# One transformer layer, sixteen batches in a pipeline: weights split once and loaded, the input's turns moved among the feed-forward, mask and sine products on GpSimd

## The chip, the cores and the metric

One core of one Trainium2 chip runs the whole program in one launch. The time is device time in microseconds (us). TensorE (PE) multiplies matrices, VectorE (DVE) and ScalarE (ACT) do elementwise work, GpSimd (POOL) does elementwise work and indirect loads, SyncE (SP) issues DMAs. Each engine works through its own list in order; semaphores tie the lists together. A profile comes from one execution, taken by the hardware profiler.

## The reference, cut to what matters

For each of 16 batches of 512 tokens x 512 features, in float32:

```python
x = relu(f + df * dt)                                # a finite-difference step over the 512 x 512 field
h = layernorm(x) * (1 + scale) + shift               # scale, shift from a time embedding
q, k, v = h @ Wq + bq, h @ Wk + bk, h @ Wv + bv      # 16 heads of 32
p = softmax(where(mask, -inf, q @ k.T / sqrt(32) + bias))   # bias: 16 x 512 x 512 per batch
h = h + (p @ v) @ Wo + bo
z = layernorm(h) * g2 + beta2
h = h + gelu2(z @ W1 + b1) @ W2 + b2                 # 2048 wide
u = gelu(h @ down + down_b); u = expert(u)           # 128 wide, one expert per batch
y = layernorm(h + u @ up + up_b) * gamma + beta
out[4i]   = y[4i]   * ct + y[4i+1] * st;  out[4i+1] = y[4i+1] * ct - y[4i]   * st   # and the same
out[4i+2] = y[4i+2] * cp + y[4i+3] * sp;  out[4i+3] = y[4i+3] * cp - y[4i+2] * sp   # with cp, sp
```

## The kernel before, in words

`field_step` does the finite differences for all batches and leaves the result in DRAM (`x1`); `prepare` makes the small constants; `layers` does the rest, and the change lies in it.

**Rounds and slots.** `layers` runs 17 rounds of 64 slots. Round n does the attention of batch n, the feed-forward and the end of batch a = n - 1, and the first steps of batch c = n + 1. Slot s of a round handles one block of attention, 128 queries of one head: PE writes the scores of block t + 3 into the one score bank (L877, the bias is added later; L878 adds the mask), DVE adds the bias and takes the row minimum (L1065, after a one-column copy "fence", L1064), ACT takes the exponential (L699), PE turns the block of slot t (four 128x128 transposes, L886) into the one bank `turned`, ACT copies it out (L707), and after every fourth block PE multiplies by V (L907). After every sixteenth the scales are turned as well (L893), and DVE scales the context out of its bank (`scale_context`, L1084). This report calls a slot light if PE has nothing in it but this.

**What else stands in a slot** is set by a table at the top of the file: `QK_AT` (slots of the q and k projections), `O_AT`, `Z_TURN_AT`, `FF_AT`, `X_TURN_AT`, `Y_TURN_AT`, `V_AT`, `UP_AT` and so on. All five engines walk the same slots, each emitting its part in its own list. Four PSUM banks `sums[0..3]` serve input turns, O, the second feed-forward product, y turns, down, expert, up and V in succession; the bank `proj` serves q, k and the first feed-forward product.

**Weights.** Each product of float32 matrices is three products of halves (hi times hi, hi times lo, lo times hi; L824, 12 matmuls for a unit). A weight unit is a 128x512 piece; there are 48 per batch, 768 in all. For each, every time, SP loads 256 KB into one of two buffers `raw` (L503, L505, L507), ACT rounds it to the hi half (`split_hi`, L691), POOL subtracts for the lo half (`split_lo`, L616). The result lies in a ring `w` of six; ACT waits there both for the raw data and for the release of the ring place, and SP loads the next raw after POOL has finished with the buffer.

**The tail of a round** for batch a and c: slot 47 last feed-forward product and y (`tail`, L1136); 49 the input of batch c is turned (`input_turns`, L842; ACT L733 and DVE L1041 make its halves `xT`); 51 y is turned (L842, ACT L797, DVE L1140), 51 and 52 q and k of batch c; 53 down; 54 expert; 55 and 56 up, with the layernorm statistics on DVE; 53 to 58 V of batch c; 57 normalise on DVE, then gamma (L658) and beta (L660) on POOL; 59 to 62 the mask of batch c as numbers on DVE (L523); 60 to 62 three of the four context pieces (ACT L729, DVE L1088); 63 the rotation on DVE: two sine products (L1168) and four multiply-adds (L1173). Then 5 to 8 O, 10 and 11 the turns of z (DVE makes its low half, L1114, while POOL adds b2 to `res`, L644), 13 first feed-forward product.

## Time and profile before

| what | value |
|---|---|
| median of 3 runs | 4944.82 us (4941.17 to 4945.67) |
| the profiled execution | 4945.61 us, span 4943.8 us, mean granted TensorE clock 0.935 |
| busy in the span | PE 4197.9 us (85%), DVE 2912.8 (59%), ACT 2416.5 (49%), POOL 1550.6 (31%) |
| chain that ended last | PE 58%, DVE 12%, POOL 5%, ACT 4%, issue 4%, DMA 4% |
| moved by DMA | 700 MB, mean 142 GB/s |

The shares are means over the field step (the first 418 us or so), 17 rounds and an end. A round has a stretch in which PE never stops (the feed-forward) and one in which it often does, so the rounds have to be read stretch by stretch. The granted clock is told as a share of 2.4 GHz: 0.50 is 1.2 GHz.

### The profile page before, as it was taken

The page shows a single profiled execution, that of the slowest core. Times are in us where ns is not written, and L with a number is a line of the kernel's source. Part 1 is how long each engine was busy: PE and PEld are TensorE (multiplying, and loading weights), DVE is VectorE, ACT ScalarE, POOL GpSimd, SP SyncE. Part 2 cuts the span into 40 slices and gives each one's busy share as a digit, 9 for nine tenths or more (in the row PEclk, how much of TensorE's full clock was granted, in tenths as well). Part 3 has the DMA queues.
Part 4 walks back from the last instruction along what each step waited for, and adds up shares of the span by engine and source line. Part 5 has one row for each costly group of instructions (what it writes and reads, how often), then busy time and mean ns, then how long its engine had stood idle before and what let it go on. Part 6 is the DMA issues. An engine that isn't in the chain of part 4 may idle for free.

```text
span 4943.8 us, 72563 instructions
## 1 busy us (share of the span) xinstructions
PE 4197.9 (85%) x25315; PEld 3075.7 (62%) x25720; DVE 2912.8 (59%) x6296; ACT 2416.5 (49%) x5064; POOL 1550.6 (31%) x1069
## 2 busy tenths in 40 slices
PE   6994789797988979797988979797978889797977
PEld 3442567575766757575766657575756667575755
DVE  8993455565555555565556555555656555555454
ACT  0002555455555555554555555455555555555542
POOL 0002124233333333233333333333333333333334
PEclk9997899899999989899999989899999989899988
DMA  3224555554545455554545455554545455554521
GB/s 118 103 95 143 168 156 163 143 153 128 162 138 164 132 154 154 143 160 125 163 133 170 135 150 152 147 165 125 161 133 164 135 148 152 151 163 126 146 88 58
DMA packets 530343, 700.26 MB, mean 142 GB/s; under 512 B 45232, under 2 KB 250848, under 8 KB 529984
## 3 DMA queue, kind: packets, MB, share of 16 engines
q1 hardware_dynamic: 521024, 677.76, 47.4%
q10 hardware_dynamic: 8448, 16.78, 0.9%
q8 instruction: 211, 3.46, 0.3%
q14 instruction: 148, 1.21, 0.1%
q0 software_dynamic: 512, 1.05, 0.1%
HBM read 527.20 MB, written 33.62 MB: 113 GB/s over the span
## 4 chain that ended last, share of the span: by engine, by line
PE 58%; DVE 12%; POOL 5%; ACT 4%; issue 4%; another core or an unknown queue 4%; DMA 4%; SPq 1%; POOLq 0%; ACTq 0%; DVEq 0%
PE bank L824 42%; PE bank L886 6%; PE bank L877 4%; PE bank L907 3%; DVE prob L1065 3%; POOL w L616 2%; PE bank L878 2%; POOL tok L658 1%; POOL tok L660 1%; DMA raw<-in_L_cond_W 1%; DVE zT L1114 1%; ACT probT L707 1%; DVE stats L511 1%; DMA stack<-parts 1%
## 5 line engine op out<-in xcount | busy, mean ns | idle before, releaser
L616 POOL TENSOR_TENSOR w<-raw,w 128x512 fp32r<-128x512 f32 x768 | 1031.8, 1348 | 2362.6 <-ACT w L691 2361.4
L707 ACT ACTIVATE probT<-bank 128x512 f32<-128x512 f32 x1024 | 609.8, 595 | 1569.4 <-PE bank L886 1565.5
L886 PE MATMUL bank<-ident,prob 128*128 128x128 f32 x4096 | 646.1, 282 | 303.6 <-ACT probT L707 281.7
L824 PE MATMUL bank<-zT,w 128*128 128x512 f32 x3072 | 828.1, 420 | 29.0 <-issue 28.1
L824 PE MATMUL bank<-w,gparts 128*128 128x512 f32 x3072 | 791.7, 406 | 13.2 <-DVE gparts L1120 13.2
L886 PEld LDWEIGHTS bank<-ident,prob 128*128 128x128 f32 x4096 | 520.7, 146 | 450.9 <-ACT prob L699 288.3
L699 ACT ACTIVATE prob<-prob,low 128x512 f32<-128x512 f32 x1024 | 732.5, 715 | 7.2 <-DVE low L1065 7.0
L824 PEld LDWEIGHTS bank<-zT,w 128*128 128x128 f32 x3072 | 597.1, 196 | 166.3 <-issue 36.9
L1065 DVE CUSTOM_DVE_ANT_0 prob<-bank,prob 128x512 f32<-128x512 f32 x1024 | 697.8, 681 | 0.3 <-issue 0.3
L824 PEld LDWEIGHTS bank<-w,gparts 128*128 128x128 f32 x3072 | 578.7, 189 | 133.8 <-POOL w L616 11.1
L877 PE MATMUL bank<-stack 128*128 128x512 f32 x1024 | 517.7, 506 | 165.7 <-DVE low L1065 148.3
L1064 DVE COPY fence<-scal 128x1 f32<-128x1 f32 x1024 | 154.7, 151 | 844.2 <-remote 558.4
L691 ACT ACTIVATE w<-raw 128x512 fp32r<-128x512 f32 x768 | 474.5, 625 | 338.1 <-DMA raw<-in_L_cond_W 133.0
L824 PE MATMUL bank<-xT,w 128*128 128x512 f32 x1536 | 421.2, 426 | 7.5 <-DVE xT L1041 4.0
L1126 DVE TENSOR_SCALAR gel<-bank,b_col 128x512 f32<-128x512 f32 x256 | 192.1, 751 | 347.3 <-PE bank L824 345.4
L877 PEld LDWEIGHTS bank<-stack 128*128 128x128 f32 x1024 | 199.7, 195 | 273.2 <-DVE low L1065 206.7
L824 PEld LDWEIGHTS bank<-xT,w 128*128 128x128 f32 x1536 | 307.2, 204 | 87.9 <-issue 18.7
L621 POOL TENSOR_TENSOR rstd<-var,minus_half 128x1 f32<-128x1 f32 x192 | 136.7, 713 | 469.8 <-DVE var L515 469.3
L878 PE MATMUL bank<-mask_add,mask_eye 128*128 128x512 bf16 x619 | 253.4, 409 | 0.0
L1129 DVE SCALAR_TENSOR_TENSOR gel<-gel 128x512 f32<-128x512 f32 x256 | 237.2, 927 | 11.7 <-ACT gel L788 11.2
L1120 DVE TENSOR_TENSOR gparts<-gel,gparts 128x512 fp32r<-128x512 f32 x256 | 216.4, 845 | 11.2 <-ACT gparts L793 11.2
L824 PE MATMUL bank<-w,zT 128*128 128x512 f32 x768 | 200.8, 411 | 10.6 <-DVE zT L1088 7.0
(175 smaller groups left out, 5197.6 us busy)
## 6 DMA issues: line engine op xcount, KB each, us to landing
prob<-in_fside_Bx16xSxS SPq DMA_DIRECT2D x512, 512.0 KB, 3.8
stack<-parts SPq DMA_DIRECT2D x1024, 128.0 KB, 3.1
raw<-in_L_cond_W SPq DMA_DIRECT2D x512, 256.0 KB, 2.7
field<-in_x SPq DMA_DIRECT2D x16, 1024.0 KB, 5.4
x<-total ACTq DMA_DIRECT2D x16, 1024.0 KB, 5.9
xin<-x SPq DMA_DIRECT2D x16, 1024.0 KB, 6.8
raw<-in_L_cond_Wq SPq DMA_DIRECT2D x64, 256.0 KB, 3.0
raw<-in_L_cond_Wk SPq DMA_DIRECT2D x64, 256.0 KB, 4.4
```

Source lines behind the costliest of these rows:

```text
L616: pool.tensor_tensor(w[m % RING][:, 1, :], raw[m % RAWS][:], w[m % RING][:, 0, :].bitcast(F32), ALU.subtract).then_inc(w_lo, 1)
L691: act.activation(w[m % RING][:, 0, :], raw[m % RAWS][:], ACT.Copy).then_inc(w_hi, 1)
L699: act.activation(prob[:, m % PROBS, :], prob[:, m % PROBS, :], ACT.Exp, bias=low[:, i:i + 1], scale=-1.0, accum_out=total[:, gg % 2, i:i + ...
L707: act.activation(probT[:, m % TURNED, :], turned[:], ACT.Copy).then_inc(turn_copied, 1)
L824: mm = te.matmul(dst, stat(hs, k), mov(hm, k), start=start and n == 0, stop=stop and n == count - 1)
L877: te.matmul(score[:], stack[:, j, 0, q * P:(q + 1) * P], stack[:, j, 1, :], start=True, stop=False)
L878: te.matmul(score[:], mask_eye[:], mask_add[:, q, :], start=False, stop=True).then_inc(score_full, 1)
L886: mm = te.transpose(turned[:, k * P:(k + 1) * P], prob[:, m % PROBS, k * P:(k + 1) * P], ident[:])
L1065: v.tensor_tensor_reduce(prob[:, m % PROBS, :], score[:], prob[:, m % PROBS, :], -1.0, MIN_START, ALU.add, ALU.min, low[:, i:i + 1]).then_ ...
L1120: v.tensor_tensor(gparts[:, f % 2, 1, :], gel[:, 1, :], gparts[:, f % 2, 0, :].bitcast(F32), ALU.subtract).then_inc(g_lo, 1)
L1126: v.tensor_scalar(gel[:, 1, :], proj[:], col["b1"][:, f:f + 1], 0.5, ALU.add, ALU.mult).then_inc(f_wide, 1)
L1129: v.scalar_tensor_tensor(gel[:, 1, :], gel[:, 0, :], 1.0, gel[:, 1, :], ALU.add, ALU.mult).then_inc(f_gel, 1)
```

## The change

1. **Weights.** Only the 48 units of batch 0 are split (`FRESH`). After each split SP stores both halves, 512 KB, to a DRAM tensor `split_w`; all 720 later units are loaded from there, both halves at once, straight into the ring `w` (`load_split`), as soon as the ring place is released. ACT and POOL have nothing to do with them.
2. **Input turns.** The four turns of batch c's input move from slot 49 to slots 36 to 39, one per slot, and go through the bank `turned` of the attention blocks in place of `sums`; PE turns the slot's block only when DVE has read the bank (`x_lo`).
3. **The table.** Feed-forward: first product at odd slots 11 to 41, second at even slots 14 to 44 (47 before). O at 3 to 6, z turns at 8 and 9. In the tail q at 45, y turns at 46, k at 47, down at 48, expert at 50, V at 50, 52, 54, 56, up at 51 and 53, normalise at 55, context pieces at 57 to 59, rotation at 62. `scale_context` moves on DVE from slot 2 of each 16 to slot 1, the slot in whose end PE makes the product it waits for.
4. **GpSimd.** The mask numbers go from DVE to POOL (slots 49, 53, 57, 61). The sine products go from DVE (two, 128x1024) to POOL (four, 128x512 with stride 4, signs included), right behind beta; DVE's rotation is two multiply-adds of 128x1024 in place of four of 128x512.
5. **The fence** (L1064), one small copy on DVE before each of the 1024 score steps, goes.

```diff
-QK_AT = ((51, 52), (0, 1), (14, 15), (31, 33))
-CTX_SCALE_AT, CTX_LAST_AT, O_AT = 2, 3, 5
-Z_TURN_AT = 10
-FF_AT = 13
+QK_AT = ((45, 47), (0, 2), (16, 18), (30, 32))
+CTX_LAST_AT, O_AT, Z_TURN_AT = 1, 3, 8
+FF1_AT, FF2_AT = 11, 14
...
-Y_AT, X_TURN_AT, Y_TURN_AT = 47, 49, 51
-DOWN_AT, EXPERT_MM_AT, UP_AT = 53, 54, 55
-V_AT = (53, 54, 57, 58)
-NORM_AT, ROTATE_AT = 57, 63
-MASK_AT = (59, 60, 61, 62)
-CTX_AT = 60
-V_BANK = (1, 2, 0, 1)
+Y_AT, Y_TURN_AT, DOWN_AT, EXPERT_MM_AT = 44, 46, 48, 50
+V_AT, UP_AT = (50, 52, 54, 56), (51, 51, 53, 53)
+V_BANK, UP_BANK = (1, 2, 3, 2), (3, 0, 1, 0)
+NORM_AT, ROTATE_AT = 55, 62
+MASK_AT = (49, 53, 57, 61)
+CTX_AT = 57
...
+FRESH = [m for m, (name, _, _) in enumerate(UNITS) if name[1] == 0]
...
+                def load_split(slot):
+
+                    for m in range(RING, len(UNITS)):
+                        if UNITS[m - RING][2] == slot and m not in ORDER:
+                            await_release(sp, m - RING)
+                            kind, _, k = UNITS[m][0]
+                            i = KINDS[kind, k]
+                            sp.wait_ge(w_stored[FRESH[i] % RING], 16 * same_place(FRESH[i], True))
+                            sp.dma_start(w[m % RING][:].rearrange("p h n -> p (h n)").bitcast(F32), split_w[i]).then_inc(w_in[m % RING], 16)
...
+                                for h in range(2):
+                                    sine = scal[:, a, 4 + 2 * h:5 + 2 * h]
+                                    pool.tensor_scalar(crossed[:, :, 2 * h], quads[:, :, 2 * h + 1], sine, None, ALU.mult).then_inc(sined, 1)
+                                    pool.tensor_scalar(crossed[:, :, 2 * h + 1], quads[:, :, 2 * h], sine, -1.0, ALU.mult, ALU.mult).then_inc(sined, 1)
...
+                        if c < B and X_TURN_AT <= s < X_TURN_AT + KB:
+                            te.wait_ge(turn_copied, block_entry(t))
+                            input_turn(c, s - X_TURN_AT)
...
                         if t < BLOCKS:
+                            if c < B and X_TURN_AT <= s < X_TURN_AT + KB:
+                                te.wait_ge(x_lo, KB * c + s - X_TURN_AT + 1)
                             turn_block(t)
...
-                    v.tensor_copy(fence[:, m % 7:m % 7 + 1], scal[:, 0, 0:1])
...
-                        if s % 16 == 2 and 2 < t <= BLOCKS + 2:
+                        if s % 16 == 1 and 1 < t <= BLOCKS + 1:
                             scale_context(t // 16 - 1)
```

**First place: POOL, the end of a batch.** `w<-raw,w` is a split's low half, `rstd<-var` a root, the next three lines up_b or bo added, gamma, beta. Before:

```order
L616 TENSOR_TENSOR w<-raw,w 128x512 x24
L652 TENSOR_TENSOR res<-tok,up_b_row 128x2048
L616 TENSOR_TENSOR w<-raw,w 128x512
L666 TENSOR_TENSOR xin<-xin,bo_row 128x2048
L616 TENSOR_TENSOR w<-raw,w 128x512 x2
L621 TENSOR_TENSOR rstd<-var,minus_half 128x1 x4
L658 TENSOR_TENSOR tok<-tok,gamma_row 128x2048
L660 TENSOR_TENSOR tok<-tok,beta_row 128x2048
L616 TENSOR_TENSOR w<-raw,w 128x512 x6
L621 TENSOR_TENSOR rstd<-var,minus_half 128x1 x4
```

and of the change (L709, L710 the sine products, L551 the mask):

```order
L718 TENSOR_TENSOR xin<-xin,bo_row 128x2048
L695 TENSOR_TENSOR res<-tok,up_b_row 128x2048
L551 TENSOR_SCALAR mask_add<-mask 128x512
L663 TENSOR_TENSOR rstd<-var,minus_half 128x1 x4
L551 TENSOR_SCALAR mask_add<-mask 128x512
L701 TENSOR_TENSOR tok<-tok,gamma_row 128x2048
L703 TENSOR_TENSOR tok<-tok,beta_row 128x2048
L709 TENSOR_SCALAR res<-tok,scal 128x512
L710 TENSOR_SCALAR res<-tok,scal 128x512
```

The splits behind gamma and beta are gone; two masks ahead of them and four sine products (L709 and L710 come twice) behind them are new, and bo is added earlier.

**Second place: PE, from the score after the last feed-forward product to down.** Before, with the semaphores waited for:

```order
L842 MATMUL bank<-ident,xin 128x128 [waits qk_full,x_ready,v_copied,y_read]
L842 MATMUL bank<-ident,xin 128x128 x15
...
L842 MATMUL bank<-ident,tok 128x128 [waits x_lo,y_read]
L842 MATMUL bank<-ident,tok 128x128 x15
L824 MATMUL bank<-xT,w 128x512 [waits qk_read,f_wide,x_lo,w_lo]
L824 MATMUL bank<-xT,w 128x512 x11
...
L824 MATMUL bank<-xT,w 128x512 [waits f_wide,qk_read,w_lo]
...
L824 MATMUL bank<-zT,down_hi 128x512 [waits y_lo]
```

and of the change (L861 is L824 before, L882 is L842, L928 the block's transposes):

```order
L861 MATMUL bank<-xT,w 128x512 [waits qk_read,f_wide,x_lo,w_in0]
L861 MATMUL bank<-xT,w 128x512 x11
L928 MATMUL bank<-ident,prob 128x128 [waits turn_copied,exped]
...
L882 MATMUL bank<-ident,tok 128x128 [waits y_read]
L882 MATMUL bank<-ident,tok 128x128 x15
...
L861 MATMUL bank<-xT,w 128x512 [waits f_wide,qk_read,w_in1]
L861 MATMUL bank<-xT,w 128x512 x11
...
L861 MATMUL bank<-zT,down_hi 128x512 [waits y_lo]
```

The input's turns are gone from here, and q of batch c stands ahead of the turns of y, not behind them.

**Third place: DVE among the feed-forward, slots 36 and 37** (L1106 score step, L1161 low half of the gelu, L1167 first product out of its bank, L1170 gelu, L1083 low half of the input):

```order
L1170 SCALAR_TENSOR_TENSOR gel<-gel 128x512 [waits f_tanh]
L1083 TENSOR_TENSOR xT<-bank,xT 128x512 [waits x_hi]
L1106 ISA prob,low<-bank,prob 128x512 [waits bias_in0,score_full]
L1106 ISA low 128x1
L1161 TENSOR_TENSOR gparts<-gel,gparts 128x512 [waits g_hi]
L1167 TENSOR_SCALAR gel<-bank,b_col 128x512 [waits g_lo,f_full]
L1083 TENSOR_TENSOR xT<-bank,xT 128x512 [waits x_hi]
```

In the odd slot the low half of the input now stands behind L1167, which waits for the product that PE makes in that slot; before, all four stood together in the tail.

## Rows read from the trace of the kernel before

**Rows 1.** Page, part 1: busy us (share of the span) and instructions of each engine.

```profile
PE 4197.9 (85%) x25315; PEld 3075.7 (62%) x25720; DVE 2912.8 (59%) x6296; ACT 2416.5 (49%) x5064; POOL 1550.6 (31%) x1069
```

**Rows 2.** Chain that ended last, in order of time: start, us, what.

```profile
898.00 4.60 POOL tok L658
...
4495.44 4.60 POOL tok L658
```

**Rows 3.** One round in seven windows: us, engines' busy us, granted clock, DMA, GB/s.

```profile
2362.29:2509.37 147.08, 145.38 (x916) 113.80 (x934) 83.59 (x196) 83.98 (x177) 51.18 (x40) 0.99 0.58 167
2509.37:2531.81 22.44, 17.33 (x127) 13.25 (x128) 11.94 (x29) 13.34 (x31) 11.15 (x4) 1.00 0.28 99
2531.81:2559.17 27.36, 25.58 (x162) 18.31 (x165) 17.73 (x49) 13.26 (x29) 6.91 (x7) 1.00 0.38 106
2559.17:2579.30 20.13, 8.29 (x62) 5.32 (x62) 9.82 (x19) 9.94 (x22) 12.40 (x6) 0.75 0.55 143
2579.30:2600.44 21.14, 15.56 (x96) 11.00 (x96) 15.69 (x36) 11.59 (x27) 2.62 (x2) 0.92 0.44 139
2600.44:2619.45 19.01, 18.22 (x141) 14.15 (x144) 12.30 (x38) 6.95 (x17) 3.51 (x5) 1.00 0.36 110
2619.45:2636.77 17.32, 7.04 (x35) 4.71 (x35) 8.56 (x15) 9.76 (x19) 9.18 (x5) 0.67 0.71 193
```

**Rows 4.** Timeline of PE: start, us, instructions, [idle before <-releaser]; feed-forward and light slots.

```profile
2401.46 0.49 PE L877 MATMUL bank<-stack 128*128 128x512 f32 x1
2401.83 3.16 PE L824 MATMUL bank<-zT,w 128*128 128x512 f32 x12
...
2443.49 0.47 PE L877 MATMUL bank<-stack 128*128 128x512 f32 x1
...
2444.90 3.04 PE L824 MATMUL bank<-zT,w 128*128 128x512 f32 x12
...
2594.44 0.49 PE L877 MATMUL bank<-stack 128*128 128x512 f32 x1
...
2596.02 0.50 PE L877 MATMUL bank<-stack 128*128 128x512 f32 x1 [0.42 <-DVE low L1065]
```

**Rows 5.** Timeline of PE, three stalls behind the feed-forward.

```profile
2521.29 1.94 PE L842 MATMUL bank<-ident,tok 128*128 128x128 f32 x16 [2.36 <-DVE xT L1041]
...
2573.84 1.09 PE L886 MATMUL bank<-ident,prob 128*128 128x128 f32 x4 [10.45 <-ACT probT L707]
...
2588.04 0.79 PE L877 MATMUL bank<-stack 128*128 128x512 f32 x1 [2.60 <-DVE low L1065]
```

**Rows 6.** Timeline of ACT behind V, and behind the z turns.

```profile
2570.32 0.63 ACT L691 ACTIVATE w<-raw 128x512 fp32r<-128x512 f32 x1 [7.14 <-DMA raw<-in_L_cond_Wo]
...
2624.85 1.40 ACT L691 ACTIVATE w<-raw 128x512 fp32r<-128x512 f32 x2 [5.55 <-DMA raw<-in_L_cond_W]
```

**Rows 7.** Timeline of POOL: gamma, beta and the addition of b2.

```profile
2557.06 4.60 POOL L658 TENSOR_TENSOR tok<-tok,gamma_row 128x2048 f32<-128x2048 f32 x1 [1.98 <-DVE tok L1023]
2561.73 4.58 POOL L660 TENSOR_TENSOR tok<-tok,beta_row 128x2048 f32<-128x2048 f32 x1
...
2628.00 4.52 POOL L644 TENSOR_TENSOR res<-res,b_row 128x2048 f32<-128x2048 f32 x1
```

**Rows 8.** Timeline of DVE: a mask, the rotation, the low half of z.

```profile
2562.53 4.06 DVE L523 TENSOR_SCALAR mask_add<-mask 128x512 bf16<-128x512 uint8 x1
...
2582.34 4.32 DVE L1173 SCALAR_TENSOR_TENSOR tok<-tok,scal,res 128x512 f32<-128x512 f32 x4
...
2628.79 4.88 DVE L1114 TENSOR_TENSOR zT<-gel,zT 128x512 fp32r<-128x512 f32 x2 [6.61 <-ACT zT L781]
```

**Rows 9.** Groups of instructions: xcount | busy us, mean ns of one | idle before, releaser.

```profile
L616 POOL TENSOR_TENSOR w<-raw,w 128x512 fp32r<-128x512 f32 x768 | 1031.8, 1348 | 2362.6 <-ACT w L691 2361.4
L1126 DVE TENSOR_SCALAR gel<-bank,b_col 128x512 f32<-128x512 f32 x256 | 192.1, 751 | 347.3 <-PE bank L824 345.4
L1041 DVE TENSOR_TENSOR xT<-bank,xT 128x512 fp32r<-128x512 f32 x64 | 39.6, 680 | 5.0 <-ACT xT L733 5.0
```

More of the change, by code:

```diff
@@ L424, in _, with layers @@
                 mm.then_inc(picked, 1)
-def layers(nc, keep, prepare_with, x1, mask, bias, ada_rows, expert_T, Wq, bq, Wk, bk, Wv, bv, Wo, bo, W1, b1, W2, b2, g2, beta2,
+def layers(nc, keep, prepare_with, x1, mask, bias, ada_rows, split_w, expert_T, Wq, bq, Wk, bk, Wv, bv, Wo, bo, W1, b1, W2, b2, g2, beta2,
            down_b, up_b, gamma, beta, out):
@@ L535, in early_statistics @@
         def early_statistics(link, v):
-            for q in range(TB):
-                number_mask(v, 0, q)
             v.wait_ge(x_in, 16)
@@ L574, in _ @@
                     load_bias(sp, pair)
-                next_units(-3)
-                next_units(-1)
+                store_split(-3)
                 for j in range(HG):
                     load_stack(0, j)
+                for slot in (-2, -1):
+                    store_split(slot)
+                    load_split(slot)
                 for n in range(B + 1):
@@ L611, in split_lo @@
                 def split_lo(slot):
-                    for m in range(len(UNITS)):
-                        if split_slot(m) == slot:
-                            pool.wait_ge(w_hi, m + 1)
-                            pool.tensor_tensor(w[m % RING][:, 1, :], raw[m % RAWS][:], w[m % RING][:, 0, :].bitcast(F32), ALU.subtract).then_inc(w_lo, 1)
+                    for m in FRESH:
+                        if SPLIT_AT[m] == slot:
+                            pool.wait_ge(w_hi, ORDER[m] + 1)
+                            pool.tensor_tensor(w[m % RING][:, 1, :], raw[ORDER[m] % RAWS][:], w[m % RING][:, 0, :].bitcast(F32), ALU.subtract).then_inc(w_lo, 1)
                 def root(needed, done, count, q):
@@ L627, in _ @@
                 split_lo(-3)
-                split_lo(-1)
+                for q in range(TB):
+                    number_mask(pool, 0, q)
                 pool.wait_ge(consts_in, 16 * 12)
@@ L631, in _ @@
                 pool.tensor_tensor(xin[0][:], xin[0][:], bcast(row["bo"]), ALU.add).then_inc(xin_biased, 1)
-                split_lo(0)
+                for slot in (-2, -1):
+                    split_lo(slot)
                 for n in range(B + 1):
@@ L748, in _ @@
                     q_hi(0, 0, c)
-                split_hi(-1)
                 for q in range(TB):
@@ L753, in _ @@
                     exp(m)
-                split_hi(0)
+                for slot in (-2, -1):
+                    split_hi(slot)
                 for n in range(B + 1):
@@ L801, in _ @@
                         if c < B:
-                            if s == X_TURN_AT:
-                                for k in range(KB):
-                                    x_hi_part(c, k)
                             if s in QK_AT[0]:
@@ L1244, in program @@
                                                          expert_b, emb, freqs, lane, identity, ada_rows)
-        layers(nc, keep, prepare_with, x1, mask, bias, ada_rows, expert_T, Wq, bq, Wk, bk, Wv, bv, Wo, bo, W1, b1, W2, b2, g2, beta2,
+        layers(nc, keep, prepare_with, x1, mask, bias, ada_rows, split_w, expert_T, Wq, bq, Wk, bk, Wv, bv, Wo, bo, W1, b1, W2, b2, g2, beta2,
                down_b, up_b, gamma, beta, out)
```

246 lines of the change are left out of this document (129 added, 117 removed).

## Prediction, made blind

> **What bounds the kernel now.** PE is busy for 85% of the span, the next engine for 59% [rows 1], but that mean hides two kinds of time. I read the chain of waits first: gamma, once per batch, stands in it at 898.00 us and 4495.44 us and 12 times between [rows 2], so a round takes 3597.44 / 13 = 276.7 us. I then cut the round that begins with a feed-forward at 2362.29 us into seven windows [rows 3]; they sum to 274.5 us. In the first, 147.1 us, PE is busy for 145.4: the feed-forward is bound by PE alone. In the other six, 127.4 us, PE is busy for 92.0, part of it at a granted clock of 0.67 to 0.92. There the order of the small steps decides, and the gain has to come from there; in the first window the change can only lose.
>
> Three stalls show who decides. From 2563.4 to 2573.84 PE waits 10.45 us for ACT [rows 5]; ACT itself waits 7.14 us for raw weights [rows 6], whose load had to wait for POOL, which was adding gamma and beta, 9.2 us [rows 7]. Ahead of the y turns PE waits 2.36 us for the input's halves [rows 5]. And behind the z turns ACT waits 5.55 us for raw weights [rows 6], and DVE's low half of z takes 4.88 us for two [rows 8], against 0.68 us for one of the same shape out of a PSUM bank [rows 9], while POOL adds b2 [rows 7].
>
> **The sum, per round.** Only stretches where PE waits count. 720 of 768 lo halves of 1.35 us [rows 9] leave POOL, and as many hi halves leave ACT; neither engine bounds a stretch by its work, so as work they count nothing. They count where they block.
>
> *Feed-forward, 147.1 us.* PE has one attention step less in it (34 slots for 35): -0.7. Each input turn now goes through `turned`: behind a score, a product begins 0.37 us later as a rule, and 1.41 us later where a turn of the scales stands between, so a turn costs 1.04; four: +4.2. In slots 37 and 39 DVE makes the low half only after it has read the product of that same slot (third place of the change): 0.75 + 0.68 us [rows 9] and about 0.15 of handing over that PE waits for: 1.6 each, +3.2; in 36 and 38 the product of about 3 us [rows 4] hides it. `scale_context`, now in slots 17 and 33, makes DVE wait for PE's last step of the slot with the low half of the gelu queued behind it (the last lines of the diff): 0.7 for each (the PSUM reader of [rows 9]) and 0.15 less the 0.37 that PE has to do, 1.15 each, +2.3. Slot 12 is light where q and k stood before: +0.8. So 156.9 us. Eight further low halves per round may also meet POOL's addition of bo (4.5 us, like the others of [rows 7]): nothing if DVE starts first, 2 us if not; I take nothing and keep 2 for the range.
>
> *Last product to down, 22.4 us.* The detour over the input's turns goes. What is left is three steps of attention at 0.7 (score 0.37 [rows 4], the block's turns about as much), q and k at 3.0 each [rows 4], the turns of y, 1.9 [rows 5], and the step with the scales, 0.7 + 1.4: 12.1 us. DVE's low halves of y stand behind k as before and are ready at about that time.
>
> *Down to the end of V, 27.4 us.* The same work over nine slots in place of six: three steps of 0.7, and 1.1 that I put down for the gelu and its table loads, behind which V's first fill no longer stands: 30.6 us.
>
> *End of V to the end of the round's slots, 20.1 us.* The 10.45 us stall and its half clock (mean 0.75) go with the splits. Seven light slots of about 1.5 us (1.58 from score to score [rows 4], with the fence in it) are 10.5. But DVE's context pieces read two SBUF operands, and they now fall into beta. **The first weighing** is here: a DVE mask took 4.06 us with beta running, and the low half of z ended 1.1 us after b2 did [rows 7, 8]. So an engine that comes second waits for the whole POOL instruction, and one context piece waits about 4 us. 14.5 us.
> The Trainium skill, "SBUF — State Buffer", section "Who interferes with whom", states it as an exclusive lock between GpSimd and a DVE instruction with two SBUF inputs, held for a full instruction. By that rule the trace agrees (4.06 and 4.88 us). It speaks against this change, since four sine products more hold the lock right where three context pieces stand.
>
> *Sines and rotation.* No row shows a one-input product on POOL with a stride of 16 bytes. Bounds: 0.6 us, an eighth of gamma's 4.6 (a quarter of the elements, one input for two), and twice the 1.35 us of [rows 9], for the stride. I take 1.35, the row of the same size: gamma, beta and four sines then end 9.2 + 5.4 = 14.6 us behind the normalise. DVE comes to slot 62 some 15.6 us behind it, so nothing; at 2.7 each, 4.4 us more. DVE's two multiply-adds of the same elements cost at most what the four did, 4.32 us [rows 8], at least half; PE waits about 4.4 us for the score behind them where it waited 2.60 [rows 5].
>
> *Then to O, 21.1 us.* 4.4 for 2.6 at the rotation: +1.8; O comes at slot 3, not 5, two light slots of 1.6 less: -3.2; the mean clock of 0.92 [rows 3] cost 1.7 of 21.1, which I give back: 18.0.
>
> *O, 19.0 us:* unchanged.
>
> *z turns to the first product, 17.3 us.* ACT's 5.55 us for raw weights go, all but about 0.8 of it idle time of PE; b2 starts at once instead of behind four splits, so that it holds a low half for some 0.9 us instead of the 3.5 that two took too long: -4.7 and -2.6. So 10.0, with the half clock (mean 0.67) as it was.
>
> Sum: 156.9 + 12.1 + 30.6 + 14.5 + 18.0 + 19.0 + 10.0 = 261.1, against 274.5 here and 276.7 in the mean round; the longer rounds have more waits for raw weights, which go too. **I take 15 us per round**, between 13.4 and 15.6. Fourteen tails (rounds 1 to 14) have it: 210. Round 0 and the feed-forward of batch 0 still split: 0. The last feed-forward gains 4 at its z turns and loses 2 at its end, where POOL's sines stand alone on the path. 4945.6 (the profiled execution; 0.8 above the median of the runs) less 212 is 4734.
>
> **Weights.** Each unit is now 512 KB for 256 KB, for the same number of DMAs. The feed-forward moves 167 GB/s at a DMA share of 0.58; the windows behind V and of the z turns 143 at 0.55 and 193 at 0.71 [rows 3]: 260 to 288 GB/s at a full share. Thirty-three units of 256 KB more are 8.7 MB on 24.6, 33.3 MB over 157 us, 212 GB/s, 0.74 to 0.82 of that. Each ring place is released five or more slots, 20 us, before its next use. So I cost it at nothing; the cover is the ring.
>
> **Rivals.**
> 1. *POOL bounds the tail:* sines at 2.7 us, the addition of bo in the way, each mask as long as a lo half. 4.4 + 2 + 1 a round less gained: 15 - 7.4 = 7.6, times 14: **4839 us**. For it: [rows 8], and that the products are strided. Against: one input, not two.
> 2. *The stalls that I add on PE are hidden* (DVE reads the bank before PE gets there, the context pieces slip in between gamma and beta): 3.2 + 2.3 + 1.5 less per round, 22 gained: **4636**. For it: PE's starts are read to 0.1 us, and half of these waits were reckoned from other lines.
> 3. *Slower:* the light slots become bound by DMA. One SP queue gets the four O units, 2.1 MB, at once when V ends, ahead of the stacks (0.5 MB) and six bias pairs (3.1 MB) that the light slots need; with `out` and two units 7.8 MB from the end of V to O, where I count 32.5 us. At 260 GB/s that is 30 us and just hidden. It decides from 32.5 + 15 = 47.5 us, 164 GB/s. At 143 GB/s, what the window there moved [rows 3], it is 54.5 us: 22 more per round, 7 lost: **5044**. Against: at 143 the share was 0.55, so the engines had room.
> 4. *It doesn't do what it says:* a PE that waits for loaded weights instead of split ones, without the gain in the tail, 4945. The waits named in the orders (second place) speak against it.
>
> **Chances.** The forecast 0.50 (4680 to 4790), rival 1 0.20, rival 2 0.19, rival 3 0.07, rival 4 and whatever lies near no change 0.04. Within 0.2%, 10 us, is about what a measurement of this kernel can tell from no change. Faster 0.88, same 0.04, slower 0.08. The range from 4630 to 4860 leaves out rivals 3 and 4, 0.11, and the outer ends of the others.
>
> **What would show it.** Right: a round of 259 to 264 us in the chain; no wait of ACT for weights; PE's idle time before the y turns gone; waits of 1 to 2 us ahead of the block's turns in slots 37 and 39, and ahead of the second product in slots 18 and 34; a context piece of some 4 us on DVE. Wrong: PE waiting for DMA on its weights or stacks; sines over 2.7 us; a feed-forward below 150 us (then rival 2).

## The result and the profile after

| | us, median | runs | ratio to the kernel before, 95% interval |
|---|---|---|---|
| before | 4945.24 | 4941.17 to 4950.87 | |
| changed | 4834.51 | 4825.57 to 4841.81 | 0.9774 [0.9755, 0.9794] |

The change saves 111 us; 211 were forecast. The time lies in the predicted range of 4630 to 4860 us and on the predicted side, but outside the 4680 to 4790 to which the forecast gave 0.50. It lies almost on the number of the first rival (4839), and that is chance: as the experiments show, it doesn't come about by that rival's mechanism. The profiled execution of the changed kernel took 4833.72 us.

The page of the changed kernel, part 1 (busy us, share of the span, instructions) and part 4 (the chain, by engine and by line):

```profile
PE 4177.3 (86%) x25329; PEld 3062.8 (63%) x25720; DVE 2653.0 (55%) x5144; ACT 2039.9 (42%) x4344; POOL 798.3 (17%) x477
...
PE 63%; DMA 8%; SPq 6%; DVE 5%; ACT 4%; issue 3%; POOL 1%; another core or an unknown queue 0%; POOLq 0%; ACTq 0%; DVEq 0%
```

Against [rows 1], POOL has lost half of its work, ACT 16% and DVE 9%, while PE is about as busy as it was: what the engines lost as work tells nothing of where the 111 us come from. In the chain DMA has grown from 4% to 8% and SyncE's queue from 1% to 6%: work that bounds nothing in the sum of the prediction.

The same seven windows of a round as in [rows 3], cut in the changed kernel at the same events (us, engines' busy us, granted clock, DMA share, GB/s):

```profile
2324.98:2481.89 156.91, 146.43 (x895) 113.69 (x911) 77.29 (x162) 66.44 (x144) 8.50 (x6) 0.99 0.70 212
2481.89:2496.60 14.71, 12.65 (x100) 10.12 (x100) 9.97 (x20) 7.37 (x16) 6.07 (x2) 1.00 0.94 248
2496.60:2525.69 29.09, 28.17 (x182) 20.35 (x184) 18.09 (x47) 16.41 (x36) 5.17 (x6) 1.00 0.25 88
2525.69:2545.35 19.66, 12.85 (x105) 8.33 (x106) 11.17 (x18) 11.03 (x25) 18.65 (x8) 0.74 0.96 260
2545.35:2563.15 17.80, 12.99 (x84) 9.63 (x84) 8.74 (x16) 7.29 (x17) 0.00 (x0) 0.90 0.61 184
2563.15:2582.07 18.92, 17.41 (x109) 13.36 (x111) 12.26 (x35) 6.85 (x16) 3.01 (x5) 1.00 0.38 133
2582.07:2591.51 9.44, 5.79 (x67) 4.59 (x67) 5.65 (x11) 8.03 (x17) 4.48 (x1) 1.00 1.02 339
```

One round can be an outlier, so I read the starts of the same PE instructions (first product of the feed-forward, block turn behind its last, first product of down, and so on) in every round of both traces. The means are over the 13 rounds behind the first that also prepare a next batch:

| stretch | before, mean | forecast | this round | mean of 13 |
|---|---|---|---|---|
| feed-forward | 147.65 | 156.9 | 156.91 | 156.35 |
| last product to down | 24.13 | 12.1 | 14.71 | 14.06 |
| down to the end of V | 27.39 | 30.6 | 29.09 | 29.39 |
| end of V to slot 63 | 20.13 | 14.5 | 19.66 | 20.48 |
| slot 63 to O | 21.21 | 18.0 | 17.80 | 18.10 |
| O | 19.00 | 19.0 | 18.92 | 18.92 |
| z turns to the first product | 17.19 | 10.0 | 9.44 | 9.45 |
| sum | 276.70 | 261.1 | 266.53 | 266.75 |

Five terms came out within 1.3 us. Two did not: 2.0 us too little in front of down, 6.0 us too little behind V, and these two windows have a DMA share of 0.94 and 0.96. A full share alone says little: behind the z turns it is 1.02, and that stretch came out in time.

The chain of the changed kernel, in order of time (start, us, what), first ahead of down, then in the light slots behind V:

```profile
2480.09 0.59 SPq L508
...
2482.94 8.00 DMA stack<-parts
...
2530.02 0.09 DVE low L1106
2530.16 0.50 PE bank L919
...
2539.21 0.60 SPq L581
2539.86 9.56 DMA stack<-parts
2549.56 0.47 PE bank L919
```

The first score behind these light slots hangs on one 128 KB part of a stack that took 9.56 us to land; the median on the page for such parts is 6.5 us (3.1 before). Ahead of it the chain runs through SyncE's issuing of the parts, one after another at 0.6 us each. Inside the light slots it is a bias that VectorE waits for:

```profile
2540.82 0.69 DVE L1106 CUSTOM_DVE_ANT_0 prob<-bank,prob 128x512 f32<-128x512 f32 x1 [2.65 <-DMA prob<-in_fside_Bx16xSxS]
```

The DMA view of the two windows (issues: KB each, median us to landing) has what it shared the queue with. From 2525.69 to 2545.35:

```profile
w<-split_w SPq DMA_DIRECT2D x4, 512.0 KB, 5.8
stack<-parts SPq DMA_DIRECT2D x16, 128.0 KB, 7.4
prob<-in_fside_Bx16xSxS SPq DMA_DIRECT2D x3, 512.0 KB, 9.8
```

That is the list of the third rival: the four O units, issued when V ends, then the stacks and the biases. Two theories could explain it, and a third could explain the time without it. **A, order:** stacks and biases wait behind units that nobody needs yet. **B, volume:** the bytes of the larger units fill the DMA engines whatever their order. **C, the lock:** GpSimd's gamma, beta and sines hold up VectorE, as the first rival has it.

### The profile page after: what moved, and what is told of

Read it like the earlier page. It is cut to its first block, busy times and chain, and to the rows that moved or that the text cites. A ratio compares the mean times of both kernels' runs of the same rounds, so it can differ in the third digit from the quotient of the medians.

```text
span 4831.9 us, 70103 instructions
## 1 busy us (share of the span) xinstructions
PE 4177.3 (86%) x25329; PEld 3062.8 (63%) x25720; DVE 2653.0 (55%) x5144; ACT 2039.9 (42%) x4344; POOL 798.3 (17%) x477
## 3 DMA queue, kind: packets, MB, share of 16 engines
q14 instruction: 130, 1.06, 0.1%
## 4 chain that ended last, share of the span: by engine, by line
PE 63%; DMA 8%; SPq 6%; DVE 5%; ACT 4%; issue 3%; POOL 1%; another core or an unknown queue 0%; POOLq 0%; ACTq 0%; DVEq 0%
PE bank L861 44%; DMA stack<-parts 8%; PE bank L928 7%; SPq L581 5%; PE bank L919 4%; PE bank L949 4%; ACT probT L746 2%; PE bank L920 2%; PE bank L882 1%; PE bank L1000 1%; PE bank L935 1%; DVE prob L1106 1%; SPq L508 1%; DVE parts L1098 1%; ACT prob L738 1%
## 5 line engine op out<-in xcount | busy, mean ns | idle before, releaser
L1106 DVE CUSTOM_DVE_ANT_0 prob<-bank,prob 128x512 f32<-128x512 f32 x1024 | 704.3, 688 | 869.2 <-remote 391.7
L861 PE MATMUL bank<-zT,w 128*128 128x512 f32 x3072 | 817.5, 416 | 51.6 <-issue 44.9
L861 PE MATMUL bank<-w,gparts 128*128 128x512 f32 x3072 | 781.8, 403 | 55.2 <-DVE gparts L1161 54.7
L928 PE MATMUL bank<-ident,prob 128*128 128x128 f32 x4096 | 642.7, 281 | 138.3 <-ACT probT L746 87.3
L861 PEld LDWEIGHTS bank<-zT,w 128*128 128x128 f32 x3072 | 591.0, 195 | 190.4 <-issue 59.0
L928 PEld LDWEIGHTS bank<-ident,prob 128*128 128x128 f32 x4096 | 514.4, 145 | 297.5 <-issue 96.6
L919 PE MATMUL bank<-stack 128*128 128x512 f32 x1024 | 514.4, 502 | 214.1 <-DMA stack<-parts 98.5
L861 PEld LDWEIGHTS bank<-w,gparts 128*128 128x128 f32 x3072 | 571.4, 189 | 174.0 <-issue 61.3
L861 PE MATMUL bank<-xT,w 128*128 128x512 f32 x1536 | 419.6, 425 | 10.2 <-DVE xT L1083 8.1
L663 POOL TENSOR_TENSOR rstd<-var,minus_half 128x1 f32<-128x1 f32 x192 | 118.2, 616 | 1737.2 <-DVE var L543 1737.1
L1167 DVE TENSOR_SCALAR gel<-bank,b_col 128x512 f32<-128x512 f32 x256 | 192.2, 751 | 347.7 <-PE bank L861 340.5
L861 PEld LDWEIGHTS bank<-xT,w 128*128 128x128 f32 x1536 | 311.1, 204 | 82.3 <-issue 9.9
L829 ACT ACTIVATE gel<-gel 128x512 f32<-128x512 f32 x256 | 160.1, 625 | 177.9 <-DVE gel L1167 177.5
L718 POOL TENSOR_TENSOR xin<-xin,bo_row 128x2048 f32<-128x2048 f32 x15 | 72.6, 4841 | 961.2 <-PE bank L882 961.2
L861 PE MATMUL bank<-w,zT 128*128 128x512 f32 x768 | 200.6, 411 | 18.0 <-DVE zT L1129 18.0
L949 PE MATMUL bank<-probT,V_main 128*32 128x128 f32 x6144 | 210.1, 278 | 0.0
L920 PEld LDWEIGHTS bank<-mask_add,mask_eye 128*128 128x128 bf16 x1024 | 101.4, 99 | 165.4 <-issue 125.8
L861 PE MATMUL bank<-w,xT 128*128 128x512 f32 x768 | 203.0, 414 | 0.0
```

The lines of the kernel that those rows point to most:

```text
L663: pool.tensor_tensor(rstd[:, q:q + 1], var[:, q:q + 1], minus_half[:, q:q + 1], ALU.pow).then_inc(done, 1)
L829: act.activation(gel[:, 0, :], gel[:, 1, :], ACT.Tanh, scale=1.702).then_inc(f_tanh, 1)
L861: mm = te.matmul(dst, stat(hs, k), mov(hm, k), start=start and n == 0, stop=stop and n == count - 1)
L919: te.matmul(score[:], stack[:, j, 0, q * P:(q + 1) * P], stack[:, j, 1, :], start=True, stop=False)
L920: te.matmul(score[:], mask_eye[:], mask_add[:, q, :], start=False, stop=True).then_inc(score_full, 1)
L928: mm = te.transpose(turned[:, k * P:(k + 1) * P], prob[:, m % PROBS, k * P:(k + 1) * P], ident[:])
```

## Experiments: what holds the light slots

Each time is compared with the 4834.51 us of the changed kernel; each run had its own runs of the kernel before beside it. Their median was 4939.03 us beside experiments 1 to 4, 4945.31 beside 5 to 8 and 4945.74 beside 9 to 11, so a difference of less than 10 us or so between two of these groups is not resolved; the ratios then say more than the times.

**1. The units on ScalarE's queue.**

```diff
@@ block.sync
                         store_split(t)
-                        load_split(t)
...
@@ block.scalar
                         split_hi(t)
+                        load_split(t - 1)
```

> The 720 loads of split units are issued from ScalarE's DMA queue, one slot after the release of their ring place, in place of SyncE's; stacks and biases stay on SyncE's. Same bytes, same work. Theory A (order: in the two windows that came out 2.6 and 5.2 us over the forecast, stacks and biases stand behind 512 KB units on one queue, and these units are not needed yet): PE's and DVE's waits for stacks and biases go, 7.8 us a round for 14 rounds = 109 us at most, so 4725 to 4775 us. Theory B (volume: these windows show a DMA share of 0.94 and 0.96, so the bytes themselves fill the DMA engines, in whatever order they come): 4815 to 4850. Theory C (the lock between GpSimd's gamma, beta and sines and VectorE's steps with two SBUF operands is what delays the light slots): 4825 to 4850.

Measured: 4901.41 us (4895.39 to 4914.96), 0.9924 [0.9897, 0.9951] of before: 67 us slower than the changed kernel, which no theory had forecast. The round's mean is 271.20 us, with 16.56 in front of down (14.06) and 157.83 in the feed-forward (156.35); behind V it is 20.13, much as it was. In the chain ahead of down the stack still takes over 8 us, with units on the other queue:

```profile
2498.11 8.71 DMA stack<-parts
```

and the page's DMA issues have it later in the median than in the changed kernel (6.5), with the two queues' shares in part 3:

```profile
q1 hardware_dynamic: 286016, 514.14, 37.3%
q10 hardware_dynamic: 112128, 394.31, 23.6%
...
stack<-parts SPq DMA_DIRECT2D x1024, 128.0 KB, 7.2
```

What waits for SyncE's transfers waits longer than in the changed kernel: PE for stacks 126.4 us in all for 98.5, VectorE for biases 127.8 for 90.6, ScalarE for stack parts 95.9 for 62.4.

```profile
PE bank L918 <- DMA stack<-parts: 126.4, 68, 6.7
```

So here the second queue was no second path. Why, I only read: both queues' transfers go through the same engines at the same time, and a stack gets a share of them, where on one queue the units issued behind it come after it. The Trainium skill says the first half of this ("DMA: Bandwidth & Descriptors", section "Issuing engines are not separate DMA queues"): DMAs of all engines end on the same 16 DMA engines and interleave. By that sentence A's forecast for this run was wrong from the start, and the trace agrees with it (7.2 us for 6.5). Two other causes stand beside this one: ScalarE now issues 720 loads, 0.33 us each in its timeline, in the same list as its exponentials and copies, and each load goes out a slot later. How much of the 67 us comes from which was not taken apart.

**2. Half of each unit.**

```diff
-sp.dma_start(w[m % RING][:].rearrange("p h n -> p (h n)").bitcast(F32), split_w[i]).then_inc(w_in[m % RING], 16)
+sp.dma_start(w[m % RING][:, 0, :].bitcast(F32), split_w[i][:, 0:D]).then_inc(w_in[m % RING], 16)
```

> Each load from the second batch on brings only the hi half of a unit, 256 KB for 512 KB; the lo halves that lie in the ring stay stale, so the products with the weights' low halves are computed on old data. Same number of DMAs and of instructions. Theories A and B both forecast the waits for stacks and biases gone: 4715 to 4760. Theory C: 4825 to 4850. A and B are told apart by the distance to the run with ScalarE's queue: A within 25 us of it, B over 50 us faster than it.

Measured: 4783.61 us (4776.72 to 4787.44), 0.9672 [0.9648, 0.9695]: 51 less, about half of what A and B had forecast and in none of the ranges. In front of down it gives 1.0 us (13.05, mean of 13), which is all that any run gives there, behind V only 1.7 (18.76). The DMA view of that window, 2502.40 to 2520.52, shows why:

```profile
stack<-parts SPq DMA_DIRECT2D x16, 128.0 KB, 6.2
prob<-in_fside_Bx16xSxS SPq DMA_DIRECT2D x3, 512.0 KB, 9.3
w<-split_w SPq DMA_DIRECT2D x4, 256.0 KB, 4.8
```

The biases still take 9.3 us. The window's row has a DMA share of 0.96 at 218 GB/s, against 0.96 at 260 in the changed kernel: nearly a quarter fewer bytes (3.95 for 5.11 MB), the same share, with nearly as many packets (2117 for 2177). By the rule that I had set (B, if this run is over 50 us faster than the one before) the 118 us between them would speak for B; but that rule took for granted that the second queue helps. The bytes alone are not it: with three quarters of them the biases are nearly as late as they were (9.3 us for 9.8). The next run decides.

**3. Only the four O units later.**

```diff
...
-    if UNITS[m - RING][2] == slot and m not in ORDER:
+    if UNITS[m - RING][2] + (4 + k if kind == "o" else 0) == slot and m not in ORDER:
```

> Only the four O units move: they are issued on SyncE's queue at slots 60 to 63, one in each, behind the stacks, in place of all four at slot 56 ahead of the stacks. Theory A: the 5.2 us between the end of V and slot 63 come back, with perhaps 1 us of them given back at O's first product: 14 rounds by 4 to 5 us, so 4760 to 4780. Theory B: 2.1 MB go into the next window (17.8 us, share 0.61), which fills up in its turn and delays O or the biases: 4815 to 4850. Theory C: 4825 to 4850.

Measured: 4763.65 us (4763.45 to 4769.39), 0.9640 [0.9617, 0.9662]: 71 less (66 by the ratios), as A forecast, with every byte still loaded. The stretch behind V falls from 20.48 to 16.62 us, the next from 18.10 to 17.06, the round to 261.78. In the same window (2496.47 to 2513.30) the same stacks and biases now land in half the time:

```profile
stack<-parts SPq DMA_DIRECT2D x16, 128.0 KB, 3.8
prob<-in_fside_Bx16xSxS SPq DMA_DIRECT2D x3, 512.0 KB, 4.4
w<-split_w SPq DMA_DIRECT2D x3, 512.0 KB, 6.7
```

Now the units are late (6.7 us), and nobody waits for them. The window moved 3.78 MB, hardly fewer than the 3.95 MB of experiment 2, whose biases took 9.3 us: with about the same bytes, the order makes the difference. The waits over the whole run have fallen too (us in total, times, longest), first in the changed kernel, then in this run:

```profile
PE bank L919 <- DMA stack<-parts: 98.5, 72, 6.1
DVE prob L1106 <- DMA prob<-in_fside_Bx16xSxS: 90.6, 36, 8.3
...
DVE prob L1107 <- DMA prob<-in_fside_Bx16xSxS: 36.1, 19, 9.4
PE bank L920 <- DMA stack<-parts: 29.4, 18, 7.0
```

A is shown, and it was the burst.

**4. No sines.**

```diff
-for h in range(2):
-    sine = scal[:, a, 4 + 2 * h:5 + 2 * h]
-    pool.tensor_scalar(crossed[:, :, 2 * h], quads[:, :, 2 * h + 1], sine, None, ALU.mult).then_inc(sined, 1)
-    pool.tensor_scalar(crossed[:, :, 2 * h + 1], quads[:, :, 2 * h], sine, -1.0, ALU.mult, ALU.mult).then_inc(sined, 1)
...
-v.wait_ge(sined, 4 * a + 4)
+v.wait_ge(affine, a + 1)
```

> The four products with the sine on GpSimd are left out (VectorE's rotation then adds what lies in their place, so the output's sine terms are not computed); gamma, beta and all else stay. Theory C (and the first rival of the prediction, GpSimd bounding the tail): the stretch from V's end to slot 63 is 3 to 5 us shorter per round, 4765 to 4795. Theories A and B: the rotation waits for VectorE's own turn anyway, so 4820 to 4840.

Measured: 4831.48 us (4821.37 to 4836.02), 0.9771 [0.9745, 0.9797]: no change that the runs can tell. The four sines, 8.2 us of GpSimd's time in the changed kernel's timeline below, cost nothing in the rounds (mean of 13 267.37 us for 266.75), so the first rival is out for this kernel, and C as far as the sines go (beta's part in it comes with experiment 8):

```profile
2528.85 4.54 POOL L703 TENSOR_TENSOR tok<-tok,beta_row 128x2048 f32<-128x2048 f32 x1
2533.49 2.88 POOL L709 TENSOR_SCALAR res<-tok,scal 128x512 f32<-128x512 f32 x1
2536.45 1.18 POOL L710 TENSOR_SCALAR res<-tok,scal 128x512 f32<-128x512 f32 x1
2537.61 2.97 POOL L709 TENSOR_SCALAR res<-tok,scal 128x512 f32<-128x512 f32 x1
2540.46 1.21 POOL L710 TENSOR_SCALAR res<-tok,scal 128x512 f32<-128x512 f32 x1
```

Only at the very end, where nothing else is left to do, they are on the path: from the last feed-forward's first product to the end this run takes 133.7 us, the changed kernel 141.0.

**5. V's units later too.**

```diff
...
+    due = SLOTS * b + 60 + k if kind == "o" else SLOTS * (b - 1) + 45 + k if kind == "v" else UNITS[m - RING][2]
-    if UNITS[m - RING][2] == slot and m not in ORDER:
+    if due == slot and m not in ORDER:
```

> Both bursts are moved behind the stacks: the four V units are issued at slots 45 to 48 (in place of 40, 41, 42 and 44), the four O units at slots 60 to 63. Against the run with O alone late (4763.65 us). Order on the queue: the stretch from the feed-forward's last product to down still misses the forecast by 2.0 us in the mean, and more in the first rounds, so 4735 to 4750. If the last stack of that stretch is late by SyncE's own issuing (0.6 us for each of 16 parts) and not by units ahead of it: 4755 to 4770. If V's units then come too late for slot 50: above 4775.

Measured: 4752.69 us (4751.84 to 4755.16), 0.9604 [0.9581, 0.9627]: 11 less than with O alone (18 by the ratios), which lies between the first two cases, or in the first. The stretches decide: the one in front of down is 13.01 us in every one of the 13 rounds (13.91 in the mean before), and 13.0 in the first round, where it had been 21.4. So the units were what delayed that stack. These stretches gain 0.9 us in 13 rounds and 8.4 in the first, 20 in all; 8 of it is lost ahead of the first feed-forward (718.68 for 710.54 us), a place at which the runs scatter, as will be seen.

## Experiments: the stalls that the prediction added to PE

**6. The scaling of the context one slot later.**

```diff
-    if s % 16 == 1 and 1 < t <= BLOCKS + 1:
+    if (s == 1 and 1 < t <= BLOCKS + 1) or s in (18, 34, 50) and t < BLOCKS:
         scale_context(t // 16 - 1)
```

> One edit on the changed kernel: the scaling of the context goes back to slots 18, 34 and 50 (where the kernel before had it); only that of a batch's last group stays in slot 1. The prediction put a stall of 1.15 us each at slots 18 and 34 on PE's path. If these stalls, measured at 1.75 us each, are on the path: 15 feed-forwards with neighbours by 2 by 1.75 us = 52 us less, minus what PE waits for otherwise, 4780 to 4800. If they are cover for other waits (the second rival, in which the added stalls are hidden): 4820 to 4840.

Measured: 4789.06 us (4778.11 to 4800.70), 0.9684 [0.9658, 0.9711]: 45 less, and the feed-forward's mean falls from 156.35 to 153.15. The row below is from PE's wait list of the changed kernel (line, waited for, us in total, times, longest); in that of this run 2.1 us in 3 times are left of it:

```profile
PE bank L861 <- DVE gparts L1161: 54.7, 33, 1.8
```

One of these waits in the changed kernel's PE timeline:

```profile
2359.96 3.00 PE L861 MATMUL bank<-w,gparts 128*128 128x512 f32 x12 [1.75 <-DVE gparts L1161]
```

The stall is on the path, with 1.75 us where the prediction had 1.15. So the second rival falls for the scalings; for the input's low halves it falls with experiment 10.

**7. The input's low half first.**

```diff
+    if c < B and X_TURN_AT <= s < X_TURN_AT + KB:
+        x_lo_part(c, s - X_TURN_AT)
     if a >= 0:
         middle(a, s)
         feed_forward(a, s)
...
-    if X_TURN_AT <= s < X_TURN_AT + KB:
-        x_lo_part(c, s - X_TURN_AT)
```

> One edit on the changed kernel: VectorE makes the low half of the input ahead of its feed-forward steps in the slot, so that in slots 37 and 39 it no longer stands behind the read of that slot's product. The prediction put 1.6 us each on PE's path; measured are 1.44. If they are on the path: 15 rounds by 2 by 1.44 = 43 us less, 4790 to 4805. If hidden, or if the product is now read that much later: 4820 to 4840.

Measured: 4823.75 us (4821.78 to 4831.10), 0.9745 [0.9722, 0.9768]: 11 less, with an interval that overlaps that of the changed kernel, so hardly a change. It lies in the range of the second case, but for a reason that neither names. The wait for the input's low half (46.0 us in 32 times in the changed kernel) is down to 5.7 us in 4 times on PE's list; that for the gelu's low half has grown from 54.7 us to 75.7. Timelines of this run, GpSimd, VectorE and PE in slots 39 and 40:

```profile
2464.24 4.60 POOL L718 TENSOR_TENSOR xin<-xin,bo_row 128x2048 f32<-128x2048 f32 x1 [68.85 <-PE bank L882]
...
2464.83 0.69 DVE L1083 TENSOR_TENSOR xT<-bank,xT 128x512 fp32r<-128x512 f32 x1 [0.81 <-ACT xT L772]
2465.44 3.95 DVE L1161 TENSOR_TENSOR gparts<-gel,gparts 128x512 fp32r<-128x512 f32 x1
...
2469.54 0.70 PE L861 MATMUL bank<-w,gparts 128*128 128x512 f32 x2 [1.66 <-DVE gparts L1161]
```

The input's low half reads a bank and an SBUF tile and takes 0.69 us in the middle of the addition of bo. The gelu's low half reads two SBUF tiles and takes 3.95 us: it ends 0.5 us after bo does. So it goes in 13 rounds of this run (3.94 to 3.96 us each); in the changed kernel none of its 256 takes over 0.70 us. This is the meeting that the prediction had left at nothing with 2 us kept for the range. In the changed kernel the gelu's low half goes first and slips in ahead of bo.
The Trainium skill, "SBUF — State Buffer", section "Who interferes with whom", has this distinction: a VectorE instruction with two SBUF inputs contends with a GpSimd instruction that reads SBUF, one with at most one such input does not (outside the modes that use both ports). By that rule the trace agrees, 3.95 against 0.69 us.

**8. The context pieces ahead of gamma and beta** (with O's units late).

```diff
-CTX_AT = 57
+CTX_AT = 50
```

> The O units are late as before (4763.65 us), and the three context pieces move from slots 57 to 60 to slots 50 to 53, ahead of gamma and beta. The lock alone (a VectorE piece with two SBUF operands waits for the whole of beta, 3.8 us for 0.75, and a second one 1.6): 3 to 3.9 us a round for 14 rounds, 4710 to 4725. If GpSimd's chain of gamma, beta and sines (17.4 us behind the normalise) then bounds the rotation, with 1 us of slack now: 4745 to 4760, and the rotation waits for GpSimd in the trace. If the lock costs nothing on the path: 4755 to 4770.

Measured: 4773.83 us (4767.20 to 4781.71), 0.9641 [0.9617, 0.9666]: as a time 10 more than with O's units late alone and above all three ranges, but the same ratio to the kernel before beside it (0.9640), so no difference is resolved. The stretches show why there is no gain. The light slots gain 2.7 us (13.93 for 16.62), the next stretch gives back 2.2 (19.30 for 17.06), and the stretches up to the end of V another 2.2 (157.71, 14.40, 29.83 for 156.52, 13.91, 29.30). With O's units late alone the first piece takes 3.90 us in the light slots, and PE waits 3.25 us for the score step queued behind it; in this run each of the 64 pieces takes 0.74 or 0.75 us (first two lines: O late alone; third: this run).

```profile
2500.80 3.90 DVE L1130 SCALAR_TENSOR_TENSOR zT<-ctxT,bv_col,zT 128x512 fp32r<-128x512 f32 x1
2505.37 0.80 PE L920 MATMUL bank<-stack 128*128 128x512 f32 x1 [3.25 <-DVE low L1107]
...
2486.39 0.75 DVE L1130 SCALAR_TENSOR_TENSOR zT<-ctxT,bv_col,zT 128x512 fp32r<-128x512 f32 x1
```

The timeline of VectorE has the new wait, and VectorE's wait list of this run has it in all 16 batches (21.0 us in 2 with O's units late alone):

```profile
2514.25 2.83 DVE L1211 SCALAR_TENSOR_TENSOR tok<-tok,scal,res 128x1024 f32<-128x1024 f32 x2 [2.20 <-POOL res L711]
...
DVE tok L1211 <- POOL res L711: 49.7, 16, 16.4
```

So the lock is on the path, with at most 2.7 us a round: the move also takes the pieces' own time, three times 0.74 us, out of these slots, and no run parts the two. And the first rival is real, one step further on: with the burst and the lock out of the way, GpSimd's 17 us from gamma to the last sine bound the tail. The 2.2 us up to the end of V no case had; the pieces now stand among VectorE's steps of down and up.

## Experiments: together

**9 to 11.** V's and O's units late with the scales of experiment 6; then the input's low half placed between the gelu's low half and the read of the product; then also the context pieces early, with the normalise one slot earlier.

```diff
 def feed_forward(a, s):
     ...
         v.tensor_tensor(gparts[:, f % 2, 1, :], ...)
+    if a + 2 < B and X_TURN_AT <= s < X_TURN_AT + KB:
+        x_lo_part(a + 2, s - X_TURN_AT)
     for f in range(NF):
         if s == ff1_slot(f):
...
-NORM_AT, ROTATE_AT = 55, 62
+NORM_AT, ROTATE_AT = 54, 62
-CTX_AT = 57
+CTX_AT = 50
```

> Both bursts of loads late (alone 81.8 us less than the changed kernel's 4834.5) and the scaling of the context in slots 18, 34 and 50 (alone 45.5 less). They lie in different stretches of the round. If the terms of a round add up, 4834.5 - 127.3 = 4707, so 4700 to 4716. If a shorter feed-forward brings the bursts back on the path: 4716 to 4740.

> As the last, and in slots 36 to 39 VectorE makes the input's low half between the low half of the gelu and the read of the slot's product. (With the input's low half first of all, the gelu's low half of slot 39 began 1.2 us behind GpSimd's addition of bo and took 3.95 us.) If two stalls of 1.44 us a round go and no low half meets bo's addition: 43 us less at most, 4664 to 4680. If one still meets it: 10 us less, 4692 to 4705.

> As the last, and the context pieces stand in slots 50 to 53 and the normalise with gamma, beta and sines behind it in slot 54 in place of 55. If GpSimd's chain of 17 us is what took back the gain of the earlier pieces (the rotation waited 2.20 us for it), starting it one slot, 3 to 4 us, earlier frees the light slots: 2.0 to 2.7 us a round, 28 to 38 us less than the last. If the normalise can't start earlier because it waits for the statistics, or the pieces delay the up products: within 10 us of the last.

Measured: 4698.16 us (0.9507 [0.9490, 0.9525]), 4643.46 us (0.9401 [0.9377, 0.9426]) and 4629.81 us (0.9371 [0.9353, 0.9389]). The first is 9 below the sum of the parts, which is within the spread of its runs, so the terms of different stretches add up. The second takes 55 where 43 was the most that its two stalls allow by the old waits; its feed-forward's mean is 149.46 us, 3.1 below the first's, which is 47 over 15 rounds; the other 8 are within the spread of the first's runs (4691.73 to 4707.24). The third takes 14 more, half of its forecast: light slots 13.98 for 16.43, but down to V's end 30.37 for 29.46, and between 940 and 4560 us PE waits 65.1 us for stacks, where the second has 7.7. The rotation's wait for GpSimd is gone but for the last two batches (21.1 us in 2 times). The windows of a round of this last version, from the feed-forward to O:

```profile
2228.93:2377.68 148.75, 146.64 (x911) 113.76 (x912) 77.98 (x162) 66.41 (x144) 8.57 (x6) 0.99 0.72 215
2377.68:2390.69 13.01, 12.69 (x102) 10.14 (x100) 8.29 (x17) 7.60 (x16) 5.12 (x2) 1.00 0.76 244
2390.69:2420.85 30.16, 28.93 (x185) 20.35 (x184) 22.32 (x53) 18.26 (x39) 9.48 (x7) 1.00 0.39 140
2420.85:2434.95 14.10, 10.48 (x107) 6.81 (x106) 6.59 (x15) 9.53 (x23) 13.74 (x7) 0.96 0.74 194
2434.95:2453.48 18.53, 14.07 (x86) 10.32 (x84) 8.66 (x16) 6.98 (x15) 1.93 (x2) 0.76 0.94 304
```

PE is now idle for 2 us of 149 in the feed-forward and 0.3 of 13 behind it. What is left open is stacks again: DMA of them is 5% of this version's chain and SyncE's issuing of their parts 2%, and no run took that issuing apart. At 4629.81 us this version beats both kernels, by 6.3% the one before.

## Why the prediction was right, and where it was wrong

**Right:** the 10.45 us stall behind V [rows 5] and ACT's waits for raw weights [rows 6] are gone, as is PE's wait ahead of the y turns; no engine became the bound by its work; the low half of z takes 2.16 us for two where it took 4.88 [rows 8]; and the stretch behind the z turns is 9.45 us for a forecast of 10.0. The stalls put into the feed-forward are there, at their slots: 1.44 us for each of the input's low halves (1.6 forecast) and 1.75 for each scaling (1.15); experiments 6 and 10 take 3.2 and 3.1 us out of the feed-forward by undoing them. That the sines cost nothing was right for the rounds, although they take 8.2 us and not 5.4. The first context piece takes 3.91 us, as forecast; but the two behind it take 1.06 and 1.67, which the prediction had at nothing.

**Right by luck, in part.** The stretch behind the z turns came out in time with a granted clock of 1.00, where the prediction left it at 0.67. In the light slots it is the other way round: the prediction let the half clock go with the stall, and it stayed (0.74 in the round shown, 0.90 in the next stretch; means of the 13 rounds 0.75 and 0.82). In the feed-forward two errors cancel: the scalings cost 0.6 us more each, and with both kinds of stall undone (experiment 10) it takes 149.46 us, where the forecast without its 3.2 and 2.3 is 151.4, so the other terms were 1.9 too high. And the mask of 4.06 us [rows 8], which the prediction takes as an instance of the lock on two SBUF inputs, has one such input; the 4.88 us there, and the 3.91 and 3.95 us here, have two.

**Wrong, the step that failed: "Weights. ... So I cost it at nothing; the cover is the ring."** The ring does cover the units: PE never waits for one in the round. What it doesn't cover is what stands behind them. The paragraph took a mean, 33.3 MB over 157 us, and the mean was right (212 GB/s over the feed-forward, exactly as worked out). But the units of a burst are issued together, when the last V product frees four places, and at that moment the light slots need their stacks and biases. In that window the share was 0.96, not 0.8. It is the third rival's mechanism in the third rival's place, at 5 us a round instead of the 22 that it had. That rival also had a term too small: it counts the stacks as 0.5 MB, but sixteen parts of 128 KB are 2.1 MB. With them its 7.8 MB are 9.4, at its 260 GB/s 36 us, and no longer hidden in the 32.5 us that it counted from V's end to O; measured are 38.6 (20.48 + 18.10). The bytes alone are still not the cause: with the same units issued later, the same way takes 33.7 us (16.62 + 17.06). Moving the burst gave back 5.0 us a round (266.75 to 261.78), and the sum of the round is then within 0.7 us of the 261.1 forecast. Its terms are not: the light slots still take 16.62 us for 14.5, the stretch in front of down 13.91 for 12.1, and the five others are all a little shorter than forecast.

**The rest of the missing 100 us.** The 13 rounds lack 15 - 9.95 = 5.05 us each, 66 in all. The first round gains nothing (275.6 for 274.0 us) where 15 was forecast: 8 of it is a late stack in front of down, which experiment 5 gives back (20.6 us in the changed kernel, 21.4 in experiment 3, 13.0 in experiment 5). Up to the first product of the first feed-forward the changed kernel is 12 us later (715.07 for 703.02). There the stores of the split units are on the same queue: the share from 430 to 500 us is 0.65 for 0.48, and the chain has a bias and a stack:

```profile
494.77 6.22 DMA prob<-in_fside_Bx16xSxS
...
512.33 11.16 DMA stack<-parts
```

No run took these stores apart, so this is read, not shown; the runs above lie between 707.8 and 718.7 there. The rest lies in the last two feed-forwards. From the first product of the last but one to that of the last, 4 us less were forecast, for the z turns; it takes 232.5 us for 232.4. From there to the end it takes 141.0 us for 137.2, 3.8 more where 2 were forecast. 66 + 17 + 12 + 4 + 2 is 101, for the 100 us between 211 forecast and 111 measured.

## What to carry to other kernels

A load that nobody is waiting for still costs, if what somebody is waiting for stands behind it on the queue: check each queue at the moment a burst of places comes free, not the mean rate over a round, and issue the burst behind the small urgent transfers. When a cover is taken away, ask which resource bounds next: here DMA order, then the lock, then GpSimd's chain stood one behind the other in the same 20 us.

## What the runs showed of the hardware that was not expected

- Moving 720 loads to a second queue made the kernel 67 us slower (experiment 1).
- Halving the units did not lower the DMA share where stacks, biases and units meet: 2117 packets and 3.95 MB in 18.12 us, 2177 packets and 5.11 MB in 19.66 us, both at 0.96. In the feed-forward of the same two runs it did: 0.54 at 153 GB/s for 0.70 at 213 GB/s (means of 13 rounds), with nearly as many packets. So neither the bytes nor the packets of a window alone told how full it was.
- Of the four sines, all of the same size and stride, the two that negate as well take 1.2 to 1.7 us and the two that don't 2.5 to 3.0, over all 16 batches. They also differ in the columns that they read and write; what makes the difference was not tried.
- A VectorE instruction with two SBUF inputs that begins while a long GpSimd instruction runs ended only after it: the gelu's low half took 3.94 to 3.96 us beside the addition of bo in 13 rounds of experiment 7, and 0.68 to 0.69 in the changed kernel, where it goes first; a context piece took 3.90 us beside beta and 0.74 or 0.75 ahead of gamma (experiment 8).
